# Casting six expert weight pieces fewer ahead of time, and transposing the first expert's rows inside the shared down product

## The chip, the cores and the metric

The kernel runs on the 8 NeuronCores of one Trainium2 chip. Each core computes one of the 8 sequences on its own, and the cores do not talk to each other. The metric is the time on the device of the slowest core, in microseconds. The cores are on two dies, 0 to 3 and 4 to 7.

## What is computed

One layer: a layer norm, then the sum of the input, a linear attention output and a mixture of experts with a shared expert. Per core the input is 2048 tokens of 1024 numbers.

```python
xn = _layernorm(x, axis=-1)
x = x + attention(xn) + ffn(xn)

# attention: 16 heads; each projection is low-rank: 32 harmonics
holo_linear(x, basis, phase, amp) = (x @ basis.T) @ (amp * cos(phase)).T

# ffn: 8 experts, the top 2 per token, F = 1408; one shared expert with 2 F = 2816
combine = zeros((T, E)); combine[t, topk_i] = topk_w
g = silu(einsum('td,edf->etf', x, w_gate)) * einsum('td,edf->etf', x, w_up)
expert_out = einsum('etf,efd->etd', g, w_down)
y = einsum('te,etd->td', combine, expert_out)
return y + swiglu_mlp(x, sw_gate, sw_up, sw_down)
```

## The kernel before

It works in four stages. First the layer norm, the projections of the queries and keys, and the routing logits. Then, in one long stage, the attention scores and weighted values of all heads, with the shared expert's gate and up products woven in between: 88 units (22 chunks of F by 4 groups of 512 tokens), counted by the semaphore `t_xu`. Third the shared down product: 16 tiles of 128 tokens; per tile 22 chunks of F by two halves and two matmuls of the attention's output accumulate into `p_o` (L528, L535), DVE adds x (L1058, semaphore `v_o`) and SP stores the tile to `out`. `p_o` has two buffers, which lie in the banks that later hold `p_g` and `p_u`. Fourth the 8 experts, one after the other. For each expert the tokens routed to it are worked on in tiles of 128; how many tiles there are is read from a table at run time (`tile_counts`) and differs between experts and between cores.

A tile of an expert: GpSimd gathers its rows from `xn_d` (L1289), PE transposes them (`x_transposes`, L545), ScalarE copies them to SBUF, PE forms the gate and up products (L572, L581), the product of both is transposed (L590), the down product goes to `p_y` (L598), ScalarE and DVE copy it to `y_sb`, and GpSimd adds it into `out` with an indirect accumulating DMA, the scatter (L1331). `y_sb` has two buffers: the copy for tile t waits for the scatter of tile t-2, and the scatter of tile t for that of tile t-1. The rows of tile t+2 are gathered at GpSimd's step of tile t (`xgr`), so behind the scatter of tile t-1, and PE transposes the rows of tile t+1 near the end of tile t. The next expert's copies of `y_sb` wait until all scatters of the expert before have landed (`g_scd`).

Weights are float32 in HBM and used as bf16, and only DMAs on GpSimd's queue cast. For expert 0, `load_piece` casts straight into SBUF, in six pieces (gate, up and down in two each), after the last attention matmuls and during the down product. For experts 1 to 7 `cast_piece` copies f32 to bf16 inside HBM ahead of time: 42 pieces, one after every second unit of the long stage, on GpSimd's queue, in between the loads of the shared weights (`load_pair`). The shared down weights come in two parts: `wd_a` (chunks 0 to 7) early, and `wd_b` (chunks 8 to 21), which takes the place of `xnh_fm` and can only be loaded when the last unit is done (`t_xu` at 88, L1281 to 1283). PE's first tile waits for `wd_b` after the matmuls of `wd_a` (L525).

SP's program ends with the experts' loads from the bf16 copies (L1377 to 1382), six pieces each, alternating between two sets of weight buffers: expert 1 as soon as the last tile of the down product is stored, expert e from 2 on when expert e-2 is done (`t_y`).

Between down product and experts, PE reads the tile counts, waits for the last add (L541), transposes the first 128 rows of expert 0 into `p_gt` (L549, L550), waits for ScalarE's copy (L560) and begins with `p_g`.

Of the kernel before, what the change touches and what calls it, by code (L numbers as in the profile page):

```python
# [16 lines left out]
NC8 = 8  # L17
NT = 16
# [3 lines left out]
E = 8  # L22
# [13 lines left out]
MT = NT  # L36
NEAR = 5
WPIECES = 6
CASTS = [(e, j) for e in range(1, E) for j in range(WPIECES)]
NG = NHEAD // 4  # L40
KEYS = [(qb, g, kc) for qb in range(NTG) for g in range(NG) for kc in range(NT)]
NKEY = len(KEYS)
# [19 lines left out]
def units_at(s, part):  # L62
# [11 lines left out]
    "dxa", "dxb", "t_dn", "v_o", "doa", "dob",  # L74
    "t_g", "t_u", "t_gt", "t_x0", "t_x1", "t_y", "a_si", "a_x0", "a_x1", "a_y",
    "v_g", "v_gt", "v_y", "d_g00", "d_g01", "d_g1", "d_g2", "g_scd",
    "dwg_first", "dwu_first", "dwd_first", "d_cast",
    "dwg0", "dwg1", "dwu0", "dwu1", "dwd0", "dwd1",
) + tuple(f"d_gr{b}_{e}" for b in range(2) for e in range(8)) + tuple(f"d_sc_{e}" for e in range(8))

# [1 line left out]
def build_nc():  # L82
# [228 lines left out]

    def weight_piece(e, j):
        b = e % 2
        kind, dst, src = weight_rows(e, j, (w_gate_h, w_up_h, w_down_h) if e == 0
                                     else (wg_d, wu_d, wdn_d))
        c0, c1 = dst
        to = (weg, weu, wed)[kind][b]
        w = D if kind == 2 else 1408
        return (to.ap()[:, c0 * w:c1 * w].rearrange("p (c f) -> p c f", c=c1 - c0),
                src.rearrange("(c p) f -> p c f", p=128))  # L320
# [4 lines left out]
        return kind, (c0, c1), tensors[kind][e, c0 * 128:c1 * 128, :]  # L325

    def weights_there(e):
        return ("_first", 32) if e == 0 else (str(e % 2), 32 * ((e + 1) // 2))

    def wd_chunk(f):  # L330
        return (wd_a, f * D) if f < WDA else (wd_b, (f - WDA) * D)
# [1 line left out]
    def tensor_program(te, S):  # L333
# [174 lines left out]
        for tg in range(NTG):  # L508
# [8 lines left out]
                               start=(g == 0), stop=(g == NG - 1))  # L517
            mm.then_inc(S["t_ro"], 1)
        te.wait_ge(S["dwd"], 16)
        for i in range(NT):  # L520
            if i >= 2:
                te.wait_ge(S["v_o"], i - 1)
            for f in range(NFS):
                if i == 0 and f == WDA:
                    te.wait_ge(S["dwd"], 48)  # L525
                wd, off = wd_chunk(f)
                for half in range(2):
                    te.matmul(p_o[i % 2][:, half * 512:half * 512 + 512],  # L528
                              g_all[:, (i * NFS + f) * 128:(i * NFS + f + 1) * 128],
                              wd[:, off + half * 512:off + half * 512 + 512],  # L530
                              start=(f == 0), stop=False)
            if i % 4 == 0:
                te.wait_ge(S["a_ro"], i // 4 + 1)
            for half in range(2):
                mm = te.matmul(p_o[i % 2][:, half * 512:half * 512 + 512],  # L535
                               reso4[:, i * 128:(i + 1) * 128],
                               w_bd[:, half * 512:half * 512 + 512], start=False, stop=True)
            mm.then_inc(S["t_dn"], 1)

        counts = tile_counts(te)  # L540
        te.wait_ge(S["v_o"], NT)  # L541

        def x_transposes(bank, src, done):
            for c in range(NC8):
                mm = te.transpose(bank[:, c * 128:(c + 1) * 128], src[:, c * 128:(c + 1) * 128],  # L545
                                  ident_bf[:])
            mm.then_inc(done, 1)

        te.wait_ge(S["d_g00"], 16)  # L549
        x_transposes(p_gt, xg0[0], S["t_x0"])  # L550
        far = []
        for e in range(E):
            b = e % 2
            k0 = e * MT

            def tile(t, e=e, k0=k0, b=b, there=weights_there(e)):
# [9 lines left out]
                def gate_up(blk):  # L566
# [4 lines left out]
                    for c in range(NC8):  # L571
                        mm = te.matmul(p_g[n % 2][:, 0:fn], xT[:, c * 128:(c + 1) * 128],  # L572
                                       weg[b][:, c * 1408 + f0:c * 1408 + f0 + fn],
                                       start=(c == 0), stop=(c == NC8 - 1))
                    mm.then_inc(S["t_g"], 1)
                    if n >= 2:
                        te.wait_ge(S["v_g"], max(n - 1, 3 * k0))
                    if t == 0 and blk == 0:
# [531 lines left out]
    def scalar_program(s, S):  # L1110
# [72 lines left out]

        s.wait_ge(S["v_nt"], 1)
        counts = tile_counts(s)
        s.wait_ge(S["v_o"], NT)
        s.wait_ge(S["t_x0"], 1)
        s.activation(xgT0[0][:], p_gt[:, :], AF.Copy).then_inc(S["a_x0"], 1)  # L1188
        far = []
# [38 lines left out]
    def gpsimd_program(g, S):  # L1228
# [54 lines left out]
        load_down(wd_b[:, 7 * D:14 * D], WDA + 7, NFS)  # L1283
        def load_piece(e, j):
            dst, src = weight_piece(e, j)
            g.dma_start(dst, src).then_inc(S[f"dw{'gud'[j // 2]}_first"], 16)

        def gather(dst, e, t, done):
            g.indirect_dma_start(dst[:, :], None, xn_d[:, :],  # L1289
# [23 lines left out]
        for e in range(E):  # L1313
            k0 = e * MT

            def tile(t, e=e, k0=k0):
                k = k0 + t
                if t == 0 and e + 2 < E:
                    g.wait_ge(S["t_x0"], e + 1)
                    gather(xg0[e % 2], e + 2, 0, f"d_g0{e % 2}")  # L1320
                if t in (1, 2) and e + 1 < E:
                    g.wait_ge(S["t_x1"], 15 * e + t)
                    gather(xgn[t], e + 1, t, f"d_g{t}")
                if 1 <= t and t + 2 < MT:
                    g.wait_ge(S["t_x1"], 15 * e + (t if t >= 3 else 0))
                    gather(xgr[t % 2], e, t + 2, f"d_gr{t % 2}_{e}")
                g.wait_ge(S["a_y"], k + 1)
                g.wait_ge(S["v_y"], k + 1)
                if t >= 1:
                    g.wait_ge(S[f"d_sc_{e}"], 16 * t)  # L1330
                g.indirect_dma_start(  # L1331
                    out_h[:, :], bass.IndirectOffsetOnAxis(ap=slot_col(tok_idx, e, t), axis=0),
                    y_sb[k % 2][:, :], None, compute_op=ALU.add).then_inc(S[f"d_sc_{e}"], 16)

            def rest(n, e=e, k0=k0):
                if n <= 2 and e + 1 < E:
                    g.wait_ge(S["t_x1"], 15 * (e + 1))
                    for t in range(n, 3):
# [12 lines left out]
    def sync_program(sy, S):  # L1351
# [22 lines left out]
        sy.wait_ge(S["doa"], 16 * (NT // 2))  # L1374
        sy.wait_ge(S["dob"], 16 * (NT // 2))
        sy.wait_ge(S["d_cast"], 16 * len(CASTS))
        for e in range(1, E):  # L1377
            if e >= 2:
                sy.wait_ge(S["t_y"], 2 * MT * (e - 1))
            for j in range(WPIECES):  # L1380
                dst, src = weight_piece(e, j)
                sy.dma_start(dst, src).then_inc(S[f"dw{'gud'[j // 2]}{e % 2}"], 16)
# [53 lines left out]
```

## Time and profile before

| | us |
|---|---|
| median of 3 runs | 1608.1 (1607.13 to 1610.88) |
| the profiled execution | 1602.01 |
| its span, slowest core | 1600.4 |
| spans of the 8 cores | 1585.7 to 1600.4 |

| engine, slowest core | busy us | share of the span |
|---|---|---|
| PE matmul | 1465.0 | 92% |
| PE weight load | 615.9 | 38% |
| ScalarE | 827.7 | 52% |
| DVE | 496.6 | 31% |
| GpSimd | 196.8 | 12% |

The profile is of one execution; its span runs from the first to the last instruction of a core. Shares of busy time are averages over stages with different limits, so they only say where to look. Times in the rows are microseconds from the start of the core's span, unless they are durations. PE is TensorE, ACT is ScalarE, POOL is GpSimd, SP is the engine that only issues DMAs. A "landing" is the time from a DMA's issue to its completion.

### The profile page before, as it was taken

The page shows a single profiled execution, that of the slowest core. Times are in us where ns is not written, and L with a number is a line of the kernel's source. Part 1 is how long each engine was busy: PE and PEld are TensorE (multiplying, and loading weights), DVE is VectorE, ACT ScalarE, POOL GpSimd, SP SyncE. Part 2 cuts the span into 40 slices and gives each one's busy share as a digit, 9 for nine tenths or more (in the row PEclk, how much of TensorE's full clock was granted, in tenths as well). Part 3 has the DMA queues.
Part 4 walks back from the last instruction along what each step waited for, and adds up shares of the span by engine and source line. Part 5 has one row for each costly group of instructions (what it writes and reads, how often), then busy time and mean ns, then how long its engine had stood idle before and what let it go on. Part 6 is the DMA issues. An engine that isn't in the chain of part 4 may idle for free.

```text
span 1600.4 us, 26415 instructions; the slowest of 8 cores (1585.7 to 1600.4 us)
## 1 busy us (share of the span) xinstructions
PE 1465.0 (92%) x9347; PEld 615.9 (38%) x9347; DVE 496.6 (31%) x871; ACT 827.7 (52%) x924; POOL 196.8 (12%) x189
## 2 busy tenths in 40 slices
PE   2657999999999999999959999999999999999995
PEld 2432333333333333333214444545454544545452
DVE  5655555533333333333211111222222222222221
ACT  3666888888989888888800000223232332323231
POOL 2430000001000000000000000112121221211111
PEclk9768999999999999999869999999999999999998
DMA  5540899999999999999999834738484775928232
GB/s 172 145 93 10 100 110 108 117 113 113 128 119 111 115 117 109 119 115 111 113 160 215 194 105 139 216 96 234 91 238 101 229 191 141 288 43 278 35 60 35
DMA packets 76474, 213.16 MB, mean 133 GB/s; under 512 B 4320, under 2 KB 26848, under 8 KB 73632
## 3 DMA queue, kind: packets, MB, share of 16 engines
q0 software_dynamic: 42112, 119.81, 56.4%
q1 hardware_dynamic: 34080, 89.92, 17.3%
q8 instruction: 85, 1.39, 0.4%
q10 hardware_dynamic: 144, 1.61, 0.3%
q14 instruction: 53, 0.43, 0.1%
HBM read 265.85 MB, written 92.54 MB: 224 GB/s over the span
## 4 chain that ended last, share of the span: by engine, by line
PE 87%; DVE 4%; DMA 3%; issue 3%; ACT 1%; POOL 1%; DVEq 0%; PEldq 0%; ACTq 0%; POOLq 0%
PE p_f L492 20%; PE p_g L572 11%; PE p_u L581 11%; PE p_y L598 11%; PE p_s L441 10%; PE p_o L528 9%; PE p_pv L455 8%; DMA wd_b<-sw_down 3%; PE p_xt L545 1%; PE p_gt L590 1%; DMA x_tm<-x 1%; PE p_q L384 1%; PE p_q L374 1%; PE p_xt L590 1%; PE p_o L535 0%
## 5 line engine op out<-in xcount | busy, mean ns | idle before, releaser
L1168 ACT ACTIVATE p_sb<-p_s,bias 128x1024 bf16<-128x1024 f32 x512 | 539.0, 1115 | 58.8 <-PE p_s L441 55.9
L572 PE MATMUL p_g<-weg,xgT 128*128 128x512 bf16 (+1 forms) x888 | 195.2, 363 | 14.2 <-PEq L644 8.8
L441 PE MATMUL p_s<-qp,resk 32*128 32x512 bf16 x1024 | 200.8, 389 | 6.4 <-ACT p_sb L1168 5.2
L581 PE MATMUL p_u<-weu,xgT 128*128 128x512 bf16 (+1 forms) x888 | 194.5, 362 | 0.0
L598 PE MATMUL p_y<-wed,gT 128*128 128x512 bf16 x814 | 193.8, 379 | 0.0
L492 PE MATMUL p_f<-xnh_fm,ws_g 128*128 128x512 bf16 x704 | 179.7, 384 | 4.1 <-DVE hg L979 3.4
L492 PE MATMUL p_f<-xnh_fm,ws_u 128*128 128x512 bf16 x704 | 177.7, 381 | 0.0
L1075 DVE SCALAR_TENSOR_TENSOR g_tm<-silu,list_w,p_u 128x512 bf16<-128x512 bf16 (+1 forms) x111 | 78.0, 703 | 289.7 <-PE p_u L581 160.8
L1200 ACT ACTIVATE silu<-p_g 128x512 bf16<-128x512 f32 (+1 forms) x111 | 62.3, 561 | 157.1 <-PE p_g L572 153.5
L441 PEld LDWEIGHTS p_s<-qp,resk 32*128 32x128 bf16 x1024 | 48.8, 91 | 225.6 <-issue 225.6
L1206 ACT ACTIVATE xgT<-p_xt 128x1024 bf16<-128x1024 bf16 x37 | 37.9, 1023 | 188.7 <-PE p_xt L545 188.7
L979 DVE SCALAR_TENSOR_TENSOR hg<-th,p_f 128x512 f32<-128x512 f32 x88 | 60.4, 687 | 227.9 <-ACT th L1177 227.9
L572 PEld LDWEIGHTS p_g<-weg,xgT 128*128 128x128 bf16 x888 | 83.3, 98 | 105.8 <-issue 29.0
L581 PEld LDWEIGHTS p_u<-weu,xgT 128*128 128x128 bf16 x888 | 87.0, 98 | 89.7 <-issue 1.1
L528 PE MATMUL p_o<-wd_b,g_all 128*128 128x512 bf16 x448 | 101.7, 385 | 13.6 <-DMA wd_b<-sw_down 13.6
L1331 POOL DMA_INDIRECT out<-y_sb,tok_idx x37 | 59.2, 1601 | 421.1 <-DVE y_sb L1098 306.1
L455 PE MATMUL p_pv<-p_sb,resv 128*32 128x512 bf16 x1024 | 103.6, 395 | 2.4 <-DVE z_sb L997 1.9
L598 PEld LDWEIGHTS p_y<-wed,gT 128*128 128x128 bf16 x814 | 75.0, 98 | 69.8
L455 PE MATMUL p_pv<-p_sb,ones_sq 128*32 128x512 bf16 x1024 | 101.6, 386 | 0.0
L986 DVE SCALAR_TENSOR_TENSOR g_all<-hg,p_f 128x512 bf16<-128x512 f32 x88 | 59.8, 680 | 125.2 <-PE p_f L492 125.2
L1188 ACT ACTIVATE xgT<-p_gt 128x1024 bf16<-128x1024 bf16 x1 | 1.0, 1023 | 178.1 <-PE p_gt L545 178.1
L492 PEld LDWEIGHTS p_f<-xnh_fm,ws_g 128*128 128x128 bf16 x704 | 59.2, 98 | 85.4 <-issue 32.7
(203 smaller groups left out, 1189.9 us busy)
## 6 DMA issues: line engine op xcount, KB each, us to landing
wg_d<-w_gate POOLq DMA_DIRECT2D x14, 1408.0 KB, 38.2
wu_d<-w_up POOLq DMA_DIRECT2D x14, 1408.0 KB, 40.4
weg<-wg_d SPq DMA_DIRECT2D x14, 1408.0 KB, 9.9
weu<-wu_d SPq DMA_DIRECT2D x14, 1408.0 KB
wdn_d<-w_down POOLq DMA_DIRECT2D x7, 1536.0 KB, 39.8
wed<-wdn_d SPq DMA_DIRECT2D x7, 1536.0 KB
wdn_d<-w_down POOLq DMA_DIRECT2D x7, 1280.0 KB, 44.3
wed<-wdn_d SPq DMA_DIRECT2D x7, 1280.0 KB
```

The lines of the kernel that those rows point to most:

```text
L441: mm = te.matmul(p_s[pr][:, j * 512:(j + 1) * 512], resk4[r0:r0 + 32, kc * 128:(kc + 1) * 128], qp[r0:r0 + 32, g * T + qb * 512:g * T + qb ...
L455: mm = te.matmul(bank[32 * j:32 * j + 32, :], lhs, p_sb[(2 * k + j // 2) % 4][:, (j % 2) * 512:(j % 2) * 512 + 512], start=(kc == 0), stop ...
L492: mm = te.matmul(p_f[part // 2][:, :], ws[b][:, c * 256 + f0:c * 256 + f0 + 128], fm(xnh_fm, c, tg), start=(c == 0), stop=(c == NC8 - 1))
L528: te.matmul(p_o[i % 2][:, half * 512:half * 512 + 512], g_all[:, (i * NFS + f) * 128:(i * NFS + f + 1) * 128], wd[:, off + half * 512:off ...
L572: mm = te.matmul(p_g[n % 2][:, 0:fn], xT[:, c * 128:(c + 1) * 128], weg[b][:, c * 1408 + f0:c * 1408 + f0 + fn], start=(c == 0), stop=(c = ...
L581: mm = te.matmul(p_u[n % 2][:, 0:fn], xT[:, c * 128:(c + 1) * 128], weu[b][:, c * 1408 + f0:c * 1408 + f0 + fn], start=(c == 0), stop=(c = ...
L598: mm = te.matmul(p_y[half][:, :], gT[k % 2][:, f * 128:(f + 1) * 128], wed[b][:, f * D + half * 512:f * D + half * 512 + 512], start=(f == ...
L979: v.scalar_tensor_tensor(hg[b][:], th[b][:], 1.0, p_f[0][:, :], ALU.add, ALU.mult).then_inc(S["v_h"], 1)
L986: v.scalar_tensor_tensor(bass.AP(g_all, (4 * tg * NFS + f) * 128, [[NFS * T, 128], [NFS * 128, 4], [1, 128]]), hg[b].ap().rearrange("p (i ...
L1075: v.scalar_tensor_tensor(g_tm[k % 2][:, f0:f0 + fn], silu[n % 2][:, 0:fn], list_w[:, k:k + 1], p_u[n % 2][:, 0:fn], ALU.mult, ALU.mult).th ...
L1168: s.activation(p_sb[k % 4][:], p_s[k % 2][:, :], AF.Exp, scale=0.125, bias=bias128[:]).then_inc(S["a_exp"], 1)
L1200: s.activation(silu[n % 2][:, 0:fn], p_g[n % 2][:, 0:fn], AF.Silu).then_inc(S["a_si"], 1)
```

## The change

Two things. The list of casts ahead starts with expert 2 instead of expert 1 (36 pieces instead of 42). The second expert's six pieces are loaded straight from the f32 weights with casting DMAs on GpSimd's queue, in the steps of the first expert's tiles: two in tile 0, two in tile 1, one each in tiles 2 and 3, each ahead of that tile's scatter; if the first expert has fewer tiles, the rest follow at its end. SP's loads start with the third expert. And the transposes of the first expert's first rows move from behind the down product to a place ahead of its last tile; the wait for the last add moves behind the first `p_g` block.

```diff
-CASTS = [(e, j) for e in range(1, E) for j in range(WPIECES)]
+DIRECT = 2
+CASTS = [(e, j) for e in range(DIRECT, E) for j in range(WPIECES)]
+SECOND = ((0, 1), (2, 3), (4,), (5,))
@@ weights_there
-        return ("_first", 32) if e == 0 else (str(e % 2), 32 * ((e + 1) // 2))
+        return (("_first", "_second")[e], 32) if e < DIRECT else (str(e % 2), 32 * (e // 2))
@@ tensor_program
         for i in range(NT):
             if i >= 2:
                 te.wait_ge(S["v_o"], i - 1)
+            if i == NT - 1:
+                te.wait_ge(S["d_g00"], 16)
+                x_transposes(p_gt, xg0[0], S["t_x0"])
             for f in range(NFS):
...
         counts = tile_counts(te)
-        te.wait_ge(S["v_o"], NT)
-        te.wait_ge(S["d_g00"], 16)
-        x_transposes(p_gt, xg0[0], S["t_x0"])
+        te.wait_ge(S["v_o"], NT - 1)
...
                     mm.then_inc(S["t_g"], 1)
+                    if n == 0:
+                        te.wait_ge(S["v_o"], NT)
@@ scalar_program
-        s.wait_ge(S["v_o"], NT)
         s.wait_ge(S["t_x0"], 1)
@@ gpsimd_program
+            def load_second(t, e=e):
+                if e == 0:
+                    for j in SECOND[t]:
+                        load_piece(1, j)
...
                     gather(xgr[t % 2], e, t + 2, f"d_gr{t % 2}_{e}")
+                if t < len(SECOND):
+                    load_second(t)
                 g.wait_ge(S["a_y"], k + 1)
...
-            def rest(n, e=e, k0=k0):
+            def rest(n, e=e, k0=k0, load_second=load_second):
+                for t in range(n, len(SECOND)):
+                    load_second(t)
@@ sync_program
-        for e in range(1, E):
-            if e >= 2:
-                sy.wait_ge(S["t_y"], 2 * MT * (e - 1))
+        for e in range(DIRECT, E):
+            sy.wait_ge(S["t_y"], 2 * MT * (e - 1))
```

## Rows read from the trace of the kernel before

**Rows 1.** Span and mean granted TensorE clock of two cores.
```profile
...
core 0: 1597.9 us, clock 0.955
...
core 6: 1600.4 us, clock 0.960
```

**Rows 2.** Timeline of core 6: start, us, engine and line, operation, [idle before, releaser].
```profile
784.71 1.99 POOL L1250 DMA_DIRECT2D wd_b<-sw_down  x2 [27.64 <-PE p_f L492]
...
811.33 5.16 PE L528 MATMUL p_o<-wd_a,g_all 128*128 128x512 bf16 x16
...
830.10 8.57 PE L528 MATMUL p_o<-wd_b,g_all 128*128 128x512 bf16 x28 [13.61 <-DMA wd_b<-sw_down]
...
838.94 3.62 PE L528 MATMUL p_o<-wd_a,g_all 128*128 128x512 bf16 x16
```

**Rows 3.** Timeline of core 0, at four places.
```profile
844.82 8.33 PE L528 MATMUL p_o<-wd_b,g_all 128*128 128x512 bf16 x28 [27.41 <-DMA wd_b<-sw_down]
...
1005.96 3.40 PE L572 MATMUL p_g<-weg,xgT 128*128 128x512 bf16 x8 [1.26 <-ACT xgT L1188]
...
1070.88 0.91 SPq L1382 DMA_DIRECT2D weg<-wg_d  x2
...
1081.33 1.89 PE L598 MATMUL p_y<-wed,gT 128*128 128x512 bf16 x8
```

**Rows 4.** The page's DMA slices: 40 of the span, busy tenths.
```profile
DMA  5540899999999999999999834738484775928232
```

**Rows 5.** Timeline of core 6 at the joint of down product and experts.
```profile
987.43 0.59 PE L535 MATMUL p_o<-w_bd,reso 128*128 128x512 bf16 x2
...
989.61 0.61 PE L545 MATMUL p_gt<-ident_bf,xg 128*128 128x128 bf16 x8 [1.58 <-DVE o L1058]
...
991.48 3.15 PE L572 MATMUL p_g<-weg,xgT 128*128 128x512 bf16 x8 [1.27 <-ACT xgT L1188]
...
992.88 0.95 POOL L1289 DMA_INDIRECT xg<-xn_d,tok_idx  x1 [78.36 <-DMA out<-o]
...
996.61 1.89 PE L572 MATMUL p_g<-weg,xgT 128*128 128x512 bf16 x8
```

**Rows 6.** Three stretches of core 6: us, busy by engine, granted clock, DMA share.
```profile
830.00:840.00 10.00, 9.90 (x35) 4.01 (x36) 0.79 (x1) 0.00 (x0) 0.00 (x0) 0.75 1.03 143
840.00:988.00 148.00, 148.00 (x686) 66.95 (x684) 17.53 (x15) 0.00 (x0) 5.64 (x6) 1.00 0.65 157
988.00:996.00 8.00, 5.15 (x23) 2.19 (x23) 1.22 (x1) 2.31 (x2) 0.95 (x1) 0.79 0.49 165
```

**Rows 7.** Loads on POOL's queue, core 6: issue times, and us to landing.
```profile
L1270 POOL DMA_DIRECT2D wdn_d<-w_down x1: 539/539/539, 671.9 to 671.9; - x1
...
DMA to landing us min/median/max: 53.6/53.6/53.6
...
L1250 POOL DMA_DIRECT2D wd_b<-sw_down x2: 991/999/1007, 784.7 to 785.7; - x2
...
DMA to landing us min/median/max: 34.7/39.5/44.2
...
L1286 POOL DMA_DIRECT2D weg<-w_gate x2: 740/746/752, 812.1 to 813.2; - x2
...
DMA to landing us min/median/max: 28.5/33.2/38.0
...
L1286 POOL DMA_DIRECT2D weu<-w_up x2: 747/754/760, 813.9 to 814.7; - x2
...
DMA to landing us min/median/max: 50.9/56.9/63.0
```

**Rows 8.** DMA view of core 6, 1053 to 1071 us: one scatter and one gather.
```profile
q0 software_dynamic: 224, 0.79, 23.3%
```

**Rows 9.** Timeline of core 6: first expert's fourth tile, second expert's first.
```profile
1053.71 0.61 PE L545 MATMUL p_xt<-ident_bf,xgr 128*128 128x128 bf16 x8
...
1082.73 1.89 PE L598 MATMUL p_y<-wed,gT 128*128 128x512 bf16 x8
```

More of the change, by code:

```diff
@@ L76 @@
     "v_g", "v_gt", "v_y", "d_g00", "d_g01", "d_g1", "d_g2", "g_scd",
-    "dwg_first", "dwu_first", "dwd_first", "d_cast",
+    "dwg_first", "dwu_first", "dwd_first", "dwg_second", "dwu_second", "dwd_second", "d_cast",
     "dwg0", "dwg1", "dwu0", "dwu1", "dwd0", "dwd1",
@@ L313, in weight_piece @@
         b = e % 2
-        kind, dst, src = weight_rows(e, j, (w_gate_h, w_up_h, w_down_h) if e == 0
+        kind, dst, src = weight_rows(e, j, (w_gate_h, w_up_h, w_down_h) if e < DIRECT
                                      else (wg_d, wu_d, wdn_d))
@@ L519, in tensor_program, with x_transposes @@
         te.wait_ge(S["dwd"], 16)
+        def x_transposes(bank, src, done):
+            for c in range(NC8):
+                mm = te.transpose(bank[:, c * 128:(c + 1) * 128], src[:, c * 128:(c + 1) * 128],
+                                  ident_bf[:])
+            mm.then_inc(done, 1)
         for i in range(NT):
@@ L540, in tensor_program @@
         counts = tile_counts(te)
-        te.wait_ge(S["v_o"], NT)
[L543 to L547, printed above, removed]
-        te.wait_ge(S["d_g00"], 16)
-        x_transposes(p_gt, xg0[0], S["t_x0"])
+        te.wait_ge(S["v_o"], NT - 1)
         far = []
@@ L1285, in load_piece @@
             dst, src = weight_piece(e, j)
-            g.dma_start(dst, src).then_inc(S[f"dw{'gud'[j // 2]}_first"], 16)
+            g.dma_start(dst, src).then_inc(S[f"dw{'gud'[j // 2]}{('_first', '_second')[e]}"], 16)
         def gather(dst, e, t, done):
@@ L1314, in gpsimd_program, with tile @@
             k0 = e * MT
-            def tile(t, e=e, k0=k0):
+            def load_second(t, e=e):
+                if e == 0:
+                    for j in SECOND[t]:
+                        load_piece(1, j)
+            def tile(t, e=e, k0=k0, load_second=load_second):
                 k = k0 + t
```

## The prediction

> **What bounds the kernel now.** I read the spans of the cores first: core 6 is the slowest with 1600.4 us, core 0 follows with 1597.9 [rows 1]. The time of a run is that of the slowest core, so each step has to be priced on more than one core. PE is busy for 92% of the span (the table above), so only places where PE stands still, or runs at a lower clock, can give anything back. The list of what PE waited for shows one such place: the shared down product waits for wd_b, 13.6 us on core 6 [rows 2] and 27.4 us on core 0 [rows 3]. The page's DMA slices say why: from the sixth slice on (200 us) the DMA engines are full, with the casts, and still are when wd_b is issued at 784.71 [rows 2, 4], so it lands behind the last of them. The second place is the joint between the down product and the experts, where PE stands for 3.5 us [rows 5]. At both places PE comes back at the lower clock, 1.2 GHz: the mean granted clock is 0.75 and 0.79 in the stretches behind them, and 1.00, which is 2.4 GHz, in the down product between [rows 6].
>
> **Part 1, six casts fewer.** CASTS now has 36 entries, the last one issued at unit 72 instead of 84, with the same spacing. The cast issued at 671.9 in the old kernel is that last one; it landed 53.6 us later, at 725.5 [rows 7], so the queue is empty for 59 us when wd_b is issued at 784.71 [rows 2]. wd_b then pays only its own transfer. Its second piece landed 10.5 us after the first (785.7+44.2 against 784.7+34.7) [rows 7]; two pieces are 21 us, plus about 2 us to start and some 3 us for the two x4 loads issued beside it (an estimate): 811. PE needs it after the 16 matmuls that begin at 811.33 and take 5.16 us, at 816.5 [rows 2]. Bounds of what is left of the wait: 0 and, if its first piece took 14 us as behind the casts, about 0 to 2 us on the core with the slowest queue; I take 0. On core 6 this gives 13.6 us, and PE does not fall back to the lower clock: the 28 matmuls after the wait took 8.57 us, while 16 take 3.62 later on, a cadence of 0.216 us, or 6.2 us for 28 [rows 2]. That is another 2.4 us. On core 0: 27.4 and 8.33-6.2 = 2.1 us [rows 3]. The casts themselves are beside PE work, and their absence in the gate and up stage gives PE nothing: no wait there names them.
>
> **Part 2, the first rows transposed inside the down product.** Before, the last p_o matmul ended at 988.02, the DVE add released the transposes at 989.61, ACT copied, and the first p_g matmul began at 991.48: 3.46 us. The first 16 expert matmuls (to the start of the second p_g block at 996.61) took 5.13 us where the cadence of 0.216 makes 3.46: 1.67 us at the lower clock [rows 5, 6]. Now the eight transposes stand ahead of the last tile, in the stream: they cost PE 0.4 to 0.6 us (0.61 with the tail of the last) [rows 5]. The ACT copy runs beside the 46 matmuls of that tile. The new wait on the gather holds back the whole last tile, but the gather is issued when half of the 16 tiles are done. The wait for the last add moves behind the first p_g block: p_g writes the banks of the other p_o buffer, and the add, which released the old transposes 1.6 us after the last p_o [rows 5], ends before that block's eight matmuls do (1.73 us at the cadence); 0 to 0.5 us, I take 0. Sum: 3.46+1.67-0.5 = 4.6 us on each core.
>
> **Without Part 3** core 6 would stand at 1600.4-13.6-2.4-4.6 = 1579.8 and core 0 at 1597.9-27.4-2.1-4.6 = 1563.8. Core 0 has 16 us in hand.
>
> **Part 3, the second expert's weights.** Before, SP loaded them as bf16. Now POOL issues six casting loads from f32: two before the scatter of tile 0, two before that of tile 1, one each before those of tiles 2 and 3. Each costs POOL about 0.75 us of issue [rows 7]; POOL otherwise waits for y_sb there, so that is hidden. SP loses six issues, and nobody else waits for it there. What matters is the queue: gathers and scatters of the first expert use the same one, and the four loads issued between 812.1 and 814.7 landed in order of issue, at 840.6, 851.2, 864.8 and 877.7 [rows 7]. So I run it as a line. Costs: a gate or up piece 10.6 us (829.9 to 840.6 to 851.2) [rows 7]; the down pieces by bytes from wd_b's 10.5 us for 1792 KB: 9.0 and 7.5; one scatter with one gather 4.2 us (23.3% of 18 us) [rows 8], by bytes 2.8 and 1.4. Zero is the first expert's first matmul. POOL is free at 4.9 (992.88+0.4 against 988.4) [rows 5], issues the gather and the first pair by 6.9, and the line moves by about 8. Pieces 0 and 1: 18.6, 29.2. Scatter 0: 32.0. Two gathers: 34.8. Pieces 2 and 3: 45.4, 56.0. Scatter 1: 58.8. Two gathers, the second with the rows of tile 4: 61.6. Piece 4: 70.6, scatter 2: 73.4, gather: 74.8, piece 5: 82.3.
>
> Against that stand two needs. PE transposes the rows of tile 4 at 60.6 (1053.71-991.48-1.67) [rows 5, 9]: 1.0 us late, on every core. And the second expert's first down product needs pieces 4 and 5: on core 6, whose first expert is one tile longer, at 1082.73-991.48-1.67 = 89.6 [rows 5, 9], after the 82.3; on core 0 at 1081.33-1005.96-1.67 = 73.7 [rows 3], and there SP adds to it: when the first expert is done, at 1070.88-1005.96-1.67 = 63.2, it issues the third expert's loads [rows 3], which moves beside the line. From about 66 (late by the 1.0, and 2 to start) the 16.3 us of work that is left is stretched. Bounds: 1.25 (the last two first-expert pieces took 13.25 us each beside the x and out transfers, against 10.6) [rows 7] and 2 (the engines shared evenly); SP is fuller here than there, so I take 1.6: piece 5 lands at 92. Core 0 stands 17 us, comes back at the lower clock, for 2 more (as in Part 1), and with the 1.0 loses 20 us. Its slack of 16 is used up.
>
> On the stretch, the Trainium skill (DMA: Bandwidth & Descriptors, Queues, rings and completion order) says that each DMA engine goes round its queues packet by packet, without a preference. Were SP and POOL to get equal turns here, the stretch would be 2, piece 5 would land at 99 and core 0 end 6 to 7 us later, near 1598. The pieces between 851.2 and 877.7 were stretched by 1.25 only, beside a queue that was not full [rows 7], so no row here decides it.
>
> **Sum.** Core 6: 1579.8+1.0 = 1580.8. Core 0: 1563.8+20 = 1583.8, now the slowest. The span falls by 16.6 us from 1600.4. The profiled execution took 1602.0 us in all; the median of the runs is 1608.1, 6 us above it, and I take the 16.6 off that: **1591.5 us**.
>
> **Rivals.** *No stall that counts in the second expert* (0.32): the pieces come a little faster than I take them, 10.0 us each or less; then piece 5 lands on core 0 by 87, its loss stays within its slack of 16, and core 6 sets the end with 1580: 1587.5 us. For it: wd_b's second piece, 1792 KB, took 10.5 us, and at that rate a gate piece of 1408 KB takes 8.3. Against: 10.6 us twice [rows 7]. The Trainium skill (the same page, Anatomy of one DMA) gives a fit of 2 us plus the bytes at 436 GB/s; with the 2.9 MB read per piece that would be under 9 us, this rival; the landings show 10.6.
> *The line is slower* (0.13): 12 us per piece, as the last two of the first expert suggest. Then the rows of tile 4 are 6.7 us late on every core, piece 5 lands on core 0 at about 101 against a need at 80.4, and core 0 ends near 1594: 1601 us.
> *The first wait stays in part* (0.08): wd_b is late because eight cores load at once, not because of the casts. With 5 us left everywhere: 1596 us. Against: the engines are full before wd_b is issued [rows 4].
> *Slower* (0.07): one mechanism, the casting loads on POOL's queue at the rate at which the casts ran, about 14 us each (the cast of 671.9 landed after 53.6 us, some four in line) [rows 7]. Then the rows of tile 4 come at 75, 14.7 us late on every core; SP's loads start at 80 beside 27 us of work, piece 5 lands at 123 against a need at 88.4; core 0 loses 53 us and ends at 1617: 1624 us. Between this and the 12 us above, core 0 passes the old time at about 12.7 us per piece.
>
> **How the numbers follow.** My forecast has 0.40, from 1588 to 1597. The range takes in the first rival, with room for runs whose slowest core is one with the long wait, and the slower line: 1582 to 1602; what is outside is the last rival and a little on both ends. A change of 0.2%, about 3 us, is what a measurement of this kernel can tell from none. Faster by more: the forecast, the first three rivals and nearly all of their spread, 0.89. Within: the upper end of the slower line, 0.04. Slower: 0.07.
>
> **What would show it.** Part 1: no wait of p_o for wd_b on any core, and the DMA slices empty between 730 and 780. Part 2: the first p_g block right behind the last p_o, at a granted clock of 1.00. Part 3: on core 0 a wait of PE at the first p_y of the second expert of 10 to 25 us, for wed; on core 6 none; a small wait at the transposes of tile 4's rows. Core 0 as the slowest core would bear out the sum, core 6 the first rival. I am wrong where the pieces do not land in a line behind the scatters, or where wd_b is still late.

## The result, and the profile after

| | before | after |
|---|---|---|
| median, runs on one chip | 1609.5 us (1607.1 to 1613.2, 4 runs) | 1585.6 us (1582.8 to 1586.7, 4 runs) |
| the profiled execution | 1602.0 us | 1585.8 us |
| span of core 6, core 0, core 3 | 1600.4, 1597.9, 1589.9 us | 1580.8, 1583.2, 1583.9 us |

The changed kernel takes 0.9847 of the time before (0.9822 to 0.9871). On a second chip the ratio was 0.9889 (0.9853 to 0.9924), 1582.2 against 1598.5 us. Executions in which one die ran slower at a lower granted clock, by up to 230 us, are left out of every median and ratio here. The forecast was 1591.5 us, with a range from 1582 to 1602.

Three cores of the changed kernel, with span and mean granted clock (they answer to [rows 1]); core 3 now ends last, with core 0 close behind:

```profile
core 0: 1583.2 us, clock 0.956
...
core 3: 1583.9 us, clock 0.956
...
core 6: 1580.8 us, clock 0.963
```

**The first wait is gone.** The DMA slices of the page of after, on core 3 (against [rows 4]):

```profile
DMA  6640597999999999993099833996477474929232
```

The 3 and the 0 are the slices from 713 to 792 us: the casts have drained before wd_b is issued. The loads of wd_b on core 3, with issue times and landings (against [rows 7]):

```profile
L1253 POOL DMA_DIRECT2D wd_b<-sw_down x2: 978/984/991, 787.4 to 788.4; - x2
...
DMA to landing us min/median/max: 18.7/23.3/27.9
```

They land at 806.1 and 816.3. The timeline of core 3 (start, us, engine and line, operation, idle before) shows what PE does with them (against [rows 2, 3]):

```profile
814.62 4.39 PE L539 MATMUL p_o<-wd_a,g_all 128*128 128x512 bf16 x16
818.84 6.21 PE L539 MATMUL p_o<-wd_b,g_all 128*128 128x512 bf16 x28
```

The 28 matmuls carry no idle time before them, and take 6.21 us instead of 8.57 and 8.33. No core has a wait for wd_b; on the eight cores its second piece is there 2.3 to 4.2 us before PE gets to it.

**The joint is closed.** The same timeline at the joint (against [rows 5]):

```profile
964.32 0.61 PE L524 MATMUL p_gt<-ident_bf,xg 128*128 128x128 bf16 x8
...
974.26 0.59 PE L546 MATMUL p_o<-w_bd,reso 128*128 128x512 bf16 x2
...
974.69 1.89 PE L574 MATMUL p_g<-weg,xgT 128*128 128x512 bf16 x8
```

The transposes stand in the stream of the down product, and the first p_g block begins behind the last p_o matmuls with no idle time between them. Two stretches of core 3, with length, busy time (and count) of PE, its weight loads, DVE, ACT and POOL, granted clock and DMA share (against [rows 6]):

```profile
970.00:978.00 8.00, 8.00 (x39) 3.55 (x38) 1.22 (x1) 1.33 (x2) 0.00 (x0) 1.00 0.12 48
978.00:990.00 12.00, 12.00 (x81) 6.63 (x80) 3.13 (x6) 2.65 (x5) 2.59 (x3) 1.00 0.65 107
```

The granted clock is 1.00 (2.4 GHz) on both sides of the joint.

**The new wait.** POOL's issues on core 3 during the first expert:

```profile
980.67 1.63 POOL L1289 DMA_DIRECT2D weg<-w_gate  x2
...
996.51 1.64 POOL L1289 DMA_DIRECT2D weu<-w_up  x2
1008.97 1.67 POOL L1341 DMA_INDIRECT out<-y_sb,tok_idx  x1 [10.82 <-DMA out<-y_sb,tok_idx]
...
1013.17 0.92 POOL L1289 DMA_DIRECT2D wed<-w_down  x1
1032.48 1.64 POOL L1341 DMA_INDIRECT out<-y_sb,tok_idx  x1 [18.40 <-DMA out<-y_sb,tok_idx]
...
1035.38 0.96 POOL L1289 DMA_DIRECT2D wed<-w_down  x1
```

The last piece leaves POOL only after an 18.4 us wait for the scatter before, which stands in the same line behind the pieces. What PE then meets on core 3:

```profile
1037.89 1.35 SPq L1393 DMA_DIRECT2D weg<-wg_d  x2
1038.39 1.89 PE L574 MATMUL p_g<-weg,xgT 128*128 128x512 bf16 x8 [1.23 <-PEq L648]
...
1064.69 3.57 PE L602 MATMUL p_y<-wed,gT 128*128 128x512 bf16 x8 [16.19 <-DMA wed<-w_down]
```

and on core 0:

```profile
1063.66 2.72 PE L602 MATMUL p_y<-wed,gT 128*128 128x512 bf16 x6 [15.98 <-DMA wed<-w_down]
```

PE stands for 16 us at the second expert's first down product, for the last piece, on cores 0 and 3. Their first expert has four tiles; SP's loads for the third expert start at 1037.89, before the last piece has landed. The other cores have no such wait. The last piece's issue and landing on core 0, core 3 and core 6, in this order:

```profile
L1289 POOL DMA_DIRECT2D wed<-w_down x1: 963/963/963, 1034.9 to 1034.9; - x1
DMA to landing us min/median/max: 28.6/28.6/28.6
```

```profile
L1289 POOL DMA_DIRECT2D wed<-w_down x1: 963/963/963, 1035.4 to 1035.4; - x1
DMA to landing us min/median/max: 29.2/29.2/29.2
```

```profile
L1289 POOL DMA_DIRECT2D wed<-w_down x1: 951/951/951, 1033.0 to 1033.0; - x1
DMA to landing us min/median/max: 20.0/20.0/20.0
```

**The books.** Each core's span in three parts, read from the timelines: the start of the down product, from there to the first p_g, from there to the end of the last p_y; what is left is the tail.

| | start of down product | down product and joint | experts | span |
|---|---|---|---|---|
| core 6 | 811.3 to 813.8 | 180.2 to 160.3 | 589.3 to 587.4 | 1600.4 to 1580.8 |
| core 0 | 812.6 to 813.9 | 193.4 to 160.0 | 573.4 to 589.6 | 1597.9 to 1583.2 |

Both cores gain 20 and 33 us in the down product. Core 0 gives 16 of its 33 back in the second expert, so that it ends within 3 us of core 6.

### The profile page after: what moved, and what is told of

Its sections match the earlier page's. It is cut to its first block, busy times and chain, and to the rows that moved or that the text cites. A ratio compares the mean times of both kernels' runs of the same rounds, so it can differ in the third digit from the quotient of the medians.

```text
span 1583.9 us, 26156 instructions; the slowest of 8 cores (1561.7 to 1583.9 us)
## 1 busy us (share of the span) xinstructions
PE 1449.7 (92%) x9258; PEld 607.0 (38%) x9258; DVE 492.3 (31%) x864; ACT 824.0 (52%) x918; POOL 196.4 (12%) x187
## 4 chain that ended last, share of the span: by engine, by line
PE 84%; DMA 5%; DVE 4%; issue 3%; ACT 2%; POOL 1%; DVEq 0%; PEldq 0%; ACTq 0%; POOLq 0%
PE p_f L494 21%; PE p_s L443 10%; PE p_y L602 10%; PE p_g L574 10%; PE p_o L539 10%; PE p_u L585 10%; PE p_pv L457 9%; DMA out<-y_sb,tok_idx 2%; DMA wed<-w_down 2%; PE p_xt L524 1%; PE p_gt L594 1%; DMA x_tm<-x 1%; PE p_q L376 1%; PE p_q L386 1%; ACT p_sb L1172 1%
## 5 line engine op out<-in xcount | busy, mean ns | idle before, releaser
L602 PE MATMUL p_y<-wed,gT 128*128 128x512 bf16 x792 | 190.4, 382 | 16.2 <-DMA wed<-w_down 16.2
L574 PE MATMUL p_g<-weg,xgT 128*128 128x512 bf16 (+1 forms) x864 | 188.7, 361 | 12.4 <-PEq L648 9.7
L585 PE MATMUL p_u<-weu,xgT 128*128 128x512 bf16 (+1 forms) x864 | 188.7, 361 | 0.0
L494 PEld LDWEIGHTS p_f<-xnh_fm,ws_u 128*128 128x128 bf16 x704 | 59.0, 98 | 83.1 <-issue 30.5
```

The lines of the kernel that those rows point to most:

```text
L494: mm = te.matmul(p_f[part // 2][:, :], ws[b][:, c * 256 + f0:c * 256 + f0 + 128], fm(xnh_fm, c, tg), start=(c == 0), stop=(c == NC8 - 1))
L585: mm = te.matmul(p_u[n % 2][:, 0:fn], xT[:, c * 128:(c + 1) * 128], weu[b][:, c * 1408 + f0:c * 1408 + f0 + fn], start=(c == 0), stop=(c = ...
L602: mm = te.matmul(p_y[half][:, :], gT[k % 2][:, f * 128:(f + 1) * 128], wed[b][:, f * D + half * 512:f * D + half * 512 + 512], start=(f == ...
```

## The experiments

Theory: the wait for wd_b was the queue of casts still draining, the joint was worth some 4 us on every core, and the new cost is the last piece landing late where SP's loads move beside it. Rivals: wd_b is late because eight cores load at once; the stall for wed belongs to the order of POOL's line alone; the median fell further than the profile because of something else than these waits. The first four runs shared one chip, the next four a second, the last three a third.

### Part 2 alone: e1_rows_only

The kernel before, with only the part of the diff that moves the transposes and the wait for the last add:

```
+            if i == NT - 1:
+                te.wait_ge(S["d_g00"], 16)
+                x_transposes(p_gt, xg0[0], S["t_x0"])
...
-        te.wait_ge(S["v_o"], NT)
-        te.wait_ge(S["d_g00"], 16)
-        x_transposes(p_gt, xg0[0], S["t_x0"])
+        te.wait_ge(S["v_o"], NT - 1)
```

> The kernel before with the second part of the change alone: the first expert's rows are transposed inside the down product; 42 casts, and SP loads the second expert. My theory: the joint of down product and experts gives 4.6 us on every core and nothing else moves, so about 1605 us against 1609.5; wd_b is still waited for, 13 to 28 us by core. Rival: the joint's gain is lost again because p_g or p_u then waits for the last add, 0 us. Second rival: with the wait for wd_b left in place the later start of wd_b's successors takes the gain, 0 us.

1594.9 us against 1598.2 for the kernel before; ratio 0.9982 (0.9960 to 1.0004). The time of the run alone can't tell it from none, since the wait for wd_b stays in it and wanders. Core by core it shows: the medians of the eight spans lie on average 4.0 us below those of the kernel before on that chip (95% interval 3.0 to 5.6, from resampling the runs; core 6: 1593.2 against 1596.3). The 4.6 that was expected lies inside. On core 6, the joint and the wait:

```profile
979.59 0.59 PE L544 MATMUL p_o<-w_bd,reso 128*128 128x512 bf16 x2
980.02 1.89 PE L572 MATMUL p_g<-weg,xgT 128*128 128x512 bf16 x8
983.49 1.89 PE L572 MATMUL p_g<-weg,xgT 128*128 128x512 bf16 x8
```

```profile
PE p_o L537 <- DMA wd_b<-sw_down: 8.2, 1, 8.2
```

The gap is closed and the first 16 expert matmuls take 3.47 us (980.02 to 983.49); the wait for wd_b is still there.

### The weights without part 2: e2_weights_only

The changed kernel with the transposes and the wait for the last add put back to where they were (the lines of the first experiment, reversed).

> The changed kernel with its second part undone: 36 casts and the second expert loaded by POOL, rows transposed behind the down product as before. My theory: the two parts do not touch each other, so each core is 4.6 us later than in the changed kernel: cores 0 and 3 near 1588, core 6 near 1585, about 1590 us. Rival: the joint is hidden by the second expert's stall on cores 0 and 3 (the queue then has 4.6 us more before it is needed): these two stay at 1584 and only core 6 moves, about 1587 us.

1583.4 us; ratio 0.9906 (0.9865 to 0.9947). The changed kernel was not run on this chip, so part 2 can't be priced from this time. No wait for wd_b, a wait for wed of 8.2 us on core 0 and 6.2 on core 3. The joint's gap is back. Its timeline on core 6, then on core 3:

```profile
972.99 0.61 PE L524 MATMUL p_gt<-ident_bf,xg 128*128 128x128 bf16 x8 [1.58 <-DVE o L1059]
974.86 3.26 PE L573 MATMUL p_g<-weg,xgT 128*128 128x512 bf16 x8 [1.27 <-ACT xgT L1189]
979.68 1.89 PE L573 MATMUL p_g<-weg,xgT 128*128 128x512 bf16 x8
```

```profile
976.93 1.89 PE L573 MATMUL p_g<-weg,xgT 128*128 128x512 bf16 x8 [1.26 <-ACT xgT L1189]
980.38 1.89 PE L573 MATMUL p_g<-weg,xgT 128*128 128x512 bf16 x8
```

After the same gap, the first 16 matmuls take 4.82 us on core 6 and 3.45 on core 3: with 36 casts the second part of part 2's gain, the clock, exists on four cores (1, 2, 5 and 6: 4.8 to 5.0 us) and not on the other four.

The expectation that the two parts do not touch each other is not borne out. POOL's first gather of expert rows and first pair of pieces, on core 3:

```profile
978.32 0.96 POOL L1290 DMA_INDIRECT xg<-xn_d,tok_idx  x1 [78.16 <-DMA out<-o]
979.28 1.63 POOL L1287 DMA_DIRECT2D weg<-w_gate  x2
```

The gather waits for a store of the down product, not for PE's transposes. So without part 2 the first pair leaves POOL 2.4 us behind the first p_g (976.93), and with it 6.0 (980.67 against 974.69): by the 3.6 us that PE gains at the joint, the pieces come later against PE's need. The last one lands 81.9 and 79.8 us behind the first p_g on cores 0 and 3 here, and 84.9 and 82.7 in the changed kernel on the second chip, where the wait for wed is 11.3 and 9.0. So on these two cores some 3 us of the joint's gain go into a longer wait, as this run's rival has it; the two kernels ran on different chips, so the size is likely and not shown.

### Six casts fewer alone: e3_36_casts

```
-CASTS = [(e, j) for e in range(1, E) for j in range(WPIECES)]
+CASTS = [(e, j) for e in range(2, E) for j in range(WPIECES)]
...
-        kind, dst, src = weight_rows(e, j, (w_gate_h, w_up_h, w_down_h) if e == 0
+        kind, dst, src = weight_rows(2 if e == 1 else e, j, (w_gate_h, w_up_h, w_down_h) if e == 0
```

> The kernel before with the six casts of expert 1 left out and nothing else: SP loads the copies of expert 2 for expert 1, so expert 1 computes with the wrong weights, at the same sizes. It prices the casts alone. My theory (the casts in the queue ahead of wd_b make the wait): no wait for wd_b on any core, core 6 at 1600.4-16.0 = 1584.4, core 0 at 1568.4, about 1586 us, and no wait for wed in the second expert. Rival (wd_b is late because eight cores load at once): the waits of 13 to 28 us stay, 1609 us.

1583.6 us; ratio 0.9922 (0.9894 to 0.9950). No core waits for wd_b or wed. Cores 0 and 3 end at 1566.5 and 1565.8, core 6 at 1580.9. So six casts fewer remove the whole first wait, and the casting loads in the first expert are what brings cores 0 and 3 back up in the changed kernel.

### The casts kept, unread: e4_42_casts

```
-CASTS = [(e, j) for e in range(DIRECT, E) for j in range(WPIECES)]
+CASTS = [(e, j) for e in range(1, E) for j in range(WPIECES)]
```

> The changed kernel with the six casts of expert 1 put back, though nobody reads them: POOL still loads the second expert from f32. My theory: the wait for wd_b is back, 13 to 28 us by core, and the clock falls behind it, while the stall in the second expert on cores 0 and 3 stays as it is (16 us): core 0 near 1612, core 3 near 1607, core 6 near 1597, about 1614 us. Rival (the casts are not the cause): 1585.6 us as in the changed kernel.

1597.3 us; ratio 0.9998 (0.9968 to 1.0029). The 1614 us that was expected is missed, since it took both waits as long as in the first profiles (13 to 28 us, and 16). On core 3 both waits stand side by side:

```profile
PE p_o L539 <- DMA wd_b<-sw_down: 16.1, 1, 16.1
...
PE p_y L602 <- DMA wed<-w_down: 10.7, 1, 10.7
```

With the six casts back, and nothing else changed, the wait for wd_b returns on all cores (9.7 to 16.1 us) and takes the gain with it. It is the casts; eight cores loading wd_b at once, as they do with 36 casts too, is not enough to make it late.

### The changed kernel again: e5_after_again

The changed kernel, unaltered, as the base of the next three.

> The changed kernel once more, on the same chip as the next three, so that their cores can be set beside it. On the chip of the last four runs the kernel before took 1601 us and its waits for wd_b were 6 to 15 us, not 14 to 27; there the two parts gave less. If the waits alone make the difference between the chips, the changed kernel itself should not differ: 1583 to 1587 us, with a stall for wed on cores 0 and 3 only, 10 to 17 us.

1582.2 us; ratio 0.9889 (0.9853 to 0.9924). Waits for wed of 11.3 us on core 0 and 9.0 on core 3, so in the profiled execution core 6 ends last (1580.5 against 1575.0 and 1574.4); in the other two runs that count it is core 3 (1579.5) and core 0 (1581.2).

### SP held until the last piece has landed: e6_sp_held

```
+        sy.wait_ge(S["dwd_second"], 32)
         for e in range(DIRECT, E):
```

> The changed kernel, with SP's loads for the third expert held back until the second expert's down pieces have landed. My theory (the line on POOL's queue is stretched by SP's loads beside it): piece 5 lands some 9 us earlier on cores 0 and 3, the stall for wed falls by 8 to 10 us against the changed kernel on the same chip, and core 6, which SP does not touch in time, sets the end: 1 to 4 us less. Rival (the line is late by its own length, SP takes turns that would be idle): the stall stays within 2 us of what it was, and the time too.

1580.3 us; ratio 0.9876 (0.9848 to 0.9904). The stall on core 3, and below it SP's first load, which now starts with it:

```profile
1048.95 0.93 SPq L1394 DMA_DIRECT2D weg<-wg_d  x2
1048.96 3.42 PE L602 MATMUL p_y<-wed,gT 128*128 128x512 bf16 x8 [3.91 <-DMA wed<-w_down]
```

On core 0 it fell from 11.3 to 3.4 us. Between the landings of the last two pieces lie 9.7 us on core 0 and 12.2 on core 3, where the kernel that does not hold SP has 17.3 and 18.1 on the same chip. So 5 to 8 us of the 9 to 11 are SP's, and the rest is the line itself; the theory had 8 to 10, which core 3 misses, and its rival 2 at most. The run's time moves by 2 us only, since core 6 now sets it in every run.

### The last two pieces together: e7_last_two_together

```
-SECOND = ((0, 1), (2, 3), (4,), (5,))
+SECOND = ((0, 1), (2, 3), (4, 5))
```

> The changed kernel with the last down piece issued together with the one before it, in tile 2's step, ahead of scatter 2 instead of behind it. My theory (a line that is never empty): piece 5 lands earlier only by the scatter and the gather that it overtakes, 4 to 7 us, so the stall on cores 0 and 3 falls by 4 to 7 us; scatter 2 and the gather of tile 5's rows land 8 to 12 us later, which core 6 has no use for within 2 us. Rival (piece 5 is late because POOL issues it late, behind its wait for scatter 1): it lands 15 us or more earlier and the stall is gone.

The profiled execution took 1583.9 us; ratio 0.9939 (0.9893 to 0.9986). The wait for wed fell to 0.6 us on core 0 and 8.9 on core 3, where it stood at 11.3 and 9.0, but the scatters behind the pieces are late now. Core 0, in order of time:

```profile
1052.01 1.59 POOL L1341 DMA_INDIRECT out<-y_sb,tok_idx  x1 [24.25 <-DMA out<-y_sb,tok_idx]
...
1061.49 0.69 DVE L1102 COPY y_sb<-p_y 128x512 f32<-128x512 f32 x1 [11.75 <-POOLq L1358]
...
1065.05 0.58 PE L594 MATMUL p_gt<-ident_bf,g_tm 128*128 128x128 bf16 x4 [4.95 <-DVE g_tm L1079]
```

A scatter waits 24.3 us for the one before it, the copies into y_sb wait 11.8 us on DVE (and 7.9 on ScalarE) for the scatters of the first expert, the silu and the g_tm of the next tile come behind them on these two engines, and so PE waits 5 us. The wait moves from the pieces to the scatters; whether the sum is a little better or worse, these runs don't settle. Against the changed kernel on this chip the last piece lands 10.6 us earlier from the first p_g on core 0 and 0.2 on core 3, so neither the theory (4 to 7) nor its rival (15 or more) fits; why the two cores differ stays open.

### The two down pieces cast ahead: e8_down_cast

```
-CASTS = [(e, j) for e in range(DIRECT, E) for j in range(WPIECES)]
+CASTS = [(1, 4), (1, 5)] + [(e, j) for e in range(DIRECT, E) for j in range(WPIECES)]
-SECOND = ((0, 1), (2, 3), (4,), (5,))
+SECOND = ((0, 1), (2, 3))
...
+        for j in (4, 5):
+            dst, src = weight_piece(1, j)
+            sy.dma_start(dst, src).then_inc(S["dwd_second"], 16)
```

> The changed kernel with the second expert's two down pieces cast ahead after all, first in the list (38 casts), and loaded by SP at the end of the down product; gate and up pieces come by POOL as in the change. My theory: the last cast is issued at unit 76 and has landed before wd_b is issued, so there is still no wait for wd_b; the line in the first expert is 17 us shorter, so nothing is waited for in the second. Cores 0 and 3 end at 1563 to 1569, core 6 sets the end at about 1580: 1 to 4 us less than the changed kernel on the same chip. Rival (two casts more are enough to delay wd_b): a wait for wd_b of several us on every core, the time within 3 us of the changed kernel or above it.

1579.7 us; ratio 0.9904 (0.9863 to 0.9944). No wait for wd_b and none for wed on any core; cores 0 and 3 end at 1565.4 and 1559.8 and core 6 at 1577.0. PE now waits 0.5 to 5.3 us for gathered rows (`p_xt` for `xgr`) on six cores, which the changed kernel's PE does on none. The interval overlaps that of the changed kernel: the stall that is gone on cores 0 and 3 was hidden behind core 6 in the changed kernel's profiled execution, and beyond core 6 by 2.5 and 4.1 us in its other two runs.

### Where the first wait begins: e10_40_casts

```
+CASTS = [(1, j) for j in range(2, WPIECES)] + [(e, j) for e in range(DIRECT, E) for j in range(WPIECES)]
+SECOND = ((0, 1),)
...
+        for j in range(2, WPIECES):
+            dst, src = weight_piece(1, j)
+            sy.dma_start(dst, src).then_inc(S[f"dw{'gud'[j // 2]}_second"], 16)
```

> 40 casts ahead: the second expert's two gate pieces come by casting loads in the first expert's first tile, its other four pieces and all later experts' from the copies, by SP; the transposes stand as in the changed kernel. The last cast is issued at unit 80, near 728 us, instead of 674. Theory A, the wait for wd_b begins only where the casts' queue reaches the issue of wd_b: with 50 to 55 us to landing the last cast is done near 780, just before wd_b is issued at about 786, so the wait is 0 to 3 us on every core. Rival B, the wait grows in proportion to the number of casts (0 at 36, 8 to 16 us at 42): 5 to 11 us at 40. No wait for wed under either, since SP brings the down pieces. Time under A about 1580, within 4 us of the changed kernel on the same chip or a little below; under B 1586 to 1592.

1578.8 us in the profiled execution, against a median of 1594.2 for the kernel before on that chip. No wait for wd_b on any core. On core 0, the last casts and wd_b:

```profile
L1273 POOL DMA_DIRECT2D wdn_d<-w_down x2: 511/517/523, 714.0 to 728.6; - x2
...
DMA to landing us min/median/max: 44.9/48.5/52.2
```

The last one, issued at 728.6, lands 44.9 us later, at 773.5; wd_b is issued at 785.2 and lands in 18.7 and 27.9 us, as it does behind 36 casts. With 42 casts, on the same chip (the next section's kernel), the last cast is issued at 757.6 and lands 48.9 us later, at 806.5, or 21 us behind the issue of wd_b. So the wait has a threshold and does not grow in proportion: in this execution four of the six casts cost PE nothing. The rest of what is seen are waits of 0.2 to 3.1 us of PE for gathered rows (`p_xt` for `xgr`), on every core.

### The kernel before, twice more: e9_before_again and e11_before_third

> The kernel before, unchanged, profiled once more, to settle the size: the median fell by 24 us where the two profiled executions differ by 16. Theory A, the forecast's own step was mis-sized there: the profiled execution of before was the fastest of its runs, and what its other runs have more is part of the wait for wd_b (the queue of casts is drained more or less late), which the change removes. Then in an execution whose span differs from 1600.4 us the wait for wd_b on the core that sets the end differs by about as much (within 2 us), and the stretches behind it (from the first p_g to the last p_y) do not. Rival B, what the other runs have more lies in all stages alike, as a lower clock or slower transfers would give: then the wait for wd_b stays at 13 to 14 us on core 6, and the expert phase or the attention stage moves with the span.

> The kernel before, unchanged, a third profile, for the same question as the second one. Theory A: across the three profiled executions the span of the slowest core follows its wait for wd_b one for one, and the expert phase stays within 2 us. Rival B: the wait for wd_b stays within 2 us and the other stages move.

1596.3 and 1602.4 us. What PE waited for on core 0 and core 6 of the first, then on core 0 and core 6 of the second (us in total, times, longest):

```profile
PE p_o L528 <- DMA wd_b<-sw_down: 14.8, 1, 14.8
```

```profile
PE p_o L528 <- DMA wd_b<-sw_down: 9.8, 1, 9.8
```

```profile
PE p_o L528 <- DMA wd_b<-sw_down: 16.2, 1, 16.2
```

```profile
PE p_o L528 <- DMA wd_b<-sw_down: 14.4, 1, 14.4
```

Over the three profiles of this kernel the wait is 27.4, 14.8 and 16.2 us on core 0 and 13.6, 9.8 and 14.4 on core 6 [rows 2, 3]. What moves it most is the landing of the last cast. On core 0 of the first profile:

```profile
L1270 POOL DMA_DIRECT2D wdn_d<-w_down x1: 521/521/521, 757.5 to 757.5; - x1
...
DMA to landing us min/median/max: 63.4/63.4/63.4
```

That is 820.9, and PE's first matmul on wd_b begins 23.9 us behind it, at 844.82 [rows 3]. In all five profiles with 42 casts (these three, e1_rows_only and e4_42_casts) and on all eight cores, this distance is 23.9 to 26.0 us, while the last cast lands anywhere between 795.6 and 823.3. So wd_b comes some 25 us behind the last cast, and the wait is what is left of that when PE gets there. Why the casts drain later in one execution than in another is not shown.

Core 0's span follows the wait: 1597.9, 1583.5 and 1585.4. The expert phase does not move: 589.3, 589.3 and 589.0 us on core 6, 573.4, 573.0 and 573.1 on core 0. Taking all 24 spans (8 cores, 3 profiles), each against its core's mean, they move by 1.1 us per us of the wait. On core 6 alone the fit is looser: its span fell by 6.0 us where the wait fell by 3.8, with 1.2 of the rest in an earlier start of the down product and 1.0 in the tail, so the 2 us that theory A allowed on the core that ends last are just missed; and in the third profile the start was 2.6 us later at nearly the same span. So the wait is the part of this kernel that wanders most, and the start of the down product, which moves by up to 6.2 us on one core, comes second.

## Why the prediction was right, and where a size was off

**Part 1** was right: no wait on any core, the second piece of wd_b lands at 816.3 where PE gets to it at 818.8, and the 28 matmuls take the 6.2 us that were worked out. The 0 that was taken had little to spare: wd_b took 28.9 us from its first issue to the end on core 3, where the working has 26.3 (784.71 to 811). The rival that eight cores load at once fell with the 36 casts alone and with the unread casts, and the five profiles with 42 casts show the price that the argument left open: PE gets wd_b some 25 us behind the landing of the last cast, so it is not the number of casts that decides but when the last one lands.

**Part 2** was right, and on core 6 within 0.3 us of its 4.6. From the last p_o's start to the first p_g it is now 0.43 us, on core 6 as on core 3, where it was 4.05 [rows 5], 3.6 us less. The first 16 matmuls take 3.47 us again instead of 5.13, 1.7 us less. The eight transposes in the stream cost 0.44 us of the 0.5 set against them (the next p_o matmul on core 3 starts at 964.76), and the moved wait of the add cost 0, as taken. That makes 4.8 us. The clock's share needs a limit: in the old profile the 16 matmuls took 4.9 to 5.1 us on all eight cores, so "on each core" holds for the change as a whole, but behind 36 casts four cores lose nothing at the joint (e2_weights_only), and there part 1 alone would have brought it. Part 2 by itself is worth 3.2 to 4.8 us a core at the joint, and on cores 0 and 3 the wait for wed likely takes some 3 us of that back.

**Part 3** was right in kind and nearly in size. The loads of the first four pieces on core 3, with issue times and landings:

```profile
L1289 POOL DMA_DIRECT2D weg<-w_gate x2: 832/832/833, 980.7 to 981.5; - x2
DMA to landing us min/median/max: 14.9/19.5/24.2
```

```profile
L1289 POOL DMA_DIRECT2D weu<-w_up x2: 833/835/837, 996.5 to 997.3; - x2
DMA to landing us min/median/max: 22.6/27.2/31.9
```

From the first p_g (974.69 on core 3) the six pieces were there at 20.9, 31.0, 44.4, 54.5, 68.8 and 89.9 us, where the line gave 18.6, 29.2, 45.4, 56.0, 70.6 and 92. They come 10.1 us apart, in pairs, close to the 10.6 taken. The need at 73.7 was 73.8 (1064.69-16.19-974.69), the stall 16.2 instead of 17. Behind the stall PE comes back at the lower clock: eight matmuls take 3.57 us where they take 1.89 elsewhere, and some 2.0 us are lost until it is back, as taken. The rows of tile 4 were not late, which takes away 1.0 us on every core.

The stretch beside SP's loads was taken as 1.6. On core 6 SP's loads start at 1052.9, when the last piece is all but there, and the last two landings lie 11.0 us apart (1042.0 and 1053.0); on core 0 and core 3, with SP beside it, 20.3 and 21.1. That is 1.9 on this leg; from SP's start to the end of the line it is about 1.7 (24.6 us from 1040, against 14.5 had piece 5 landed as on core 6, 1.5 us later). On the second chip, with SP held and not held, the same leg gives 1.8 on core 0 and 1.5 on core 3. The Trainium skill (DMA: Bandwidth & Descriptors, Queues, rings and completion order) says that an engine takes its queues in turn, packet by packet; equal turns would make it 2. The trace lies below that, at 1.5 to 1.9, and above the 1.25 of the old trace's nearest rows. (The "near 1598" that the prediction gives core 0 for a stretch of 2 is the time of the run; core 0's own end by that sum is near 1590.) Piece 5 still came 2 us ahead of the forecast, because piece 4 was there at 68.8, before the stretch could reach it, where the working would have it at 73.4 (66+4.6 times 1.6).

**The sum.** Core 6 was to end at 1580.8 and ended at 1580.8; core 0 at 1583.8, and ended at 1583.2. Both are partly luck. On core 6 the down product began 2.5 us later than in the old profile; the other way went the 1.0 us at tile 4 that did not come, 0.7 at PE's first 16 matmuls on wd_a, which no term has, 0.2 more of part 2 and smaller differences. On core 0 the second expert cost 18 us in place of 20 (no 1.0 at tile 4, and a stall of 16.0 for 17) and the down product gave 0.9 more than the sum has; a start 1.3 us later and a tail 1.2 us longer took most of it back. In the seven runs of the changed kernel on two chips core 0 or core 3 ends last in five and core 6 in two, so the forecast's slowest core is seen more often than that of the first rival. Core 3, not core 0, is last; the working never priced it, though its first expert is as long as core 0's and the wait for wed strikes both alike.

**The median** is where the size was off. The step reads "the median of the runs is 1608.1, 6 us above it, and I take the 16.6 off that". Profile against profile the time fell by 16.3 us, as forecast; the medians fell by 24. It took for granted that what the other runs have above the profile stays. The profile shown was faster than all four of the old kernel's runs, that of the new one sits at its median, and the one wait of the old kernel that wanders most between its three profiles (by 4.6 us on core 6 and 12.6 on core 0) is the one that the change takes away. None of those four runs was profiled, so that it was this wait in them is likely, and not shown. On the second chip the two medians lay 16.4 us apart (1598.53 and 1582.15), close to the 16.6; the old kernel's median was 1598.2, 1598.5 and 1594.2 us on the later three chips, so the 24 us are those of the first one.

## What to carry to other kernels

A load that waits behind a queue is priced by one sum: when the last entry ahead of it lands, plus the load's own time behind it (here some 25 us), against when it is needed; work taken out of the queue beyond that point is bought for nothing, and moving it into a later stage can cost what it saved. A bulk load on a queue that also carries gathers and scatters can delay them (here a scatter waited 18.4 us), so put it where the next need is farthest, and look at what another engine's queue begins at that time. And where a change removes a wait that differs between executions, price it on more than one of them: one profile is one draw of that wait.

## What the runs showed of the hardware that was not expected

- PE got wd_b 23.9 to 26.0 us behind the landing of the last cast, on every core of five profiles, while that landing moved by 28 us (795.6 to 823.3).
- The same gap of PE at the joint was followed by matmuls at the lower clock on core 6 and at the full one on core 3, in the same execution (16 matmuls in 4.82 and 3.45 us), and on four cores each way in all.
- A scatter that took POOL 1.7 us to issue waited 18.4 us, and 24.3 to 26.8 with two pieces ahead of it, for the scatter before it in the same queue.
- Two casting loads issued one behind the other landed 10.1 us apart, twice. The fit of the Trainium skill (DMA: Bandwidth & Descriptors, Anatomy of one DMA), 2 us plus the bytes at 436 GB/s, would give under 9 us (an estimate) for the 2.9 MB that such a piece reads; the measured 10.1 decides.
